# A half-batch's router chain moved into the last attention rounds, Gelus between context copies, ten rounding copies on POOL, and a softmax written with tanh

## The chip, the cores and the metric

The kernel runs on the eight cores of one Trainium2 chip. The batch of 16 sequences is split, two sequences (512 tokens) to a core; the cores exchange nothing. The time is device time in microseconds of the slowest core; the profile is one execution, traced on that core (core 5).

## The reference

The input x is 16 sequences of 256 tokens with 128 features. Three layers are added to it: a transformer block f, a retention layer r, and the block f again with the same weights. All products are in float32.

```python
x = x + 0.5 * f(layernorm(x)); x = x + r(layernorm(x)); x = x + 0.5 * f(layernorm(x))

def f(x):
    xn = rmsnorm(x, gamma1)                     # 16 heads of 64, rotary q and k
    attn_out = softmax(causal(q @ k.T / 8)) @ v @ o_w + o_b + xn
    an = rmsnorm(attn_out, gamma2)
    shared = gelu(an @ sh_w1 + sh_b1) @ sh_w2 + sh_b2
    aff = softmax(an @ router_w + router_b)     # 31 experts
    gates = aff where it is one of the 3 largest, else 0
    routed = sum_e gates[e] * (gelu(an @ re_w1[e] + re_b1[e]) @ re_w2[e] + re_b2[e])
    return shared + routed + an + attn_out      # every expert is computed
```

## The kernel before, in words

Each engine has a program of its own, written out by hand; semaphores (`Signal`, with `at(layer, n)` for the n-th event of a layer) order them. An engine executes in order, so a wait holds all that is behind it. A float32 product is made of three steps of a rounded form (`product`): high weights by high activations, low by high, high by low; "triple" below means these three. A tensor is split by a rounding copy (high, `actH` or `gated` even) and a subtraction (low).

The block f runs twice: as layer FFN0 (the first pass, some 5 to 166 us of the span) and FFN1 (the second pass, 211 us to the end). A core's two sequences are the first and the second half, g = 0 and 1.

- **Attention** (`attention`) has 16 units u (half, pair of heads) in rounds. In a round PE adds masks and makes scores (L972, L981, into `scores`), DVE takes maxima (L1448, L1449), ACT exponentials with sums (L736, into `G`), DVE reciprocals (L1443), POOL normalises (L585). Three rounds later PE transposes the probabilities into `transposes` (L995), ACT copies them to `PT` (L720), PE makes the context in a bank (L1008, L1009), ACT copies it to `C` (L730). The output product (L954) follows pair by pair. Rounds 16 to 18 are the tail, without new scores. `transposed` makes zT, the router's input (L929), `high_part` (L699) and `low_part` (L1377) split it.
- **Router** (`router`, `route_step` 0 to 11): PE's logits, then on DVE bias (0), maximum (1), subtraction (2); ACT's exponential (L754); on DVE sum (3, L1506), reciprocal (4, L1508), scaling (5, L1510), top three (6 to 8), gates and their split (9 to 11). `gates_transposed` and a copy (L1529) bring them to `gates`. The first half's chain is DVE's `routing`, the second half's is spread over the expert loop.
- **Experts** (`experts`) have 64 items e: per half the shared expert (k = 0) and 31 experts. Per item: PE's first triple (`expert_in`, L923, 8 items ahead in the loop, through three PSUM places), ACT's Gelu into `V` (`hidden`, L790), PE's spread of the gate over partitions (`spread`, L1115), DVE's gating (L1544), the rounding copy (ACT L805 where `high_by_act(e)`, else POOL L607), the subtraction (DVE L1548, or POOL L612 where `low_by_pool(e)`), and PE's second triple (`expert_out`, L1124). `spread(e)` waits for the gating two spreads back. Before the second half's z can be made, ACT squares its attention output (`squares`, L748), behind DVE's sum with the residual (`attended`, L1471) and ahead of DVE's `mean_square` (L1476), POOL's reciprocal root (`rsqrt`, L538) and DVE's normalising (L1481).

The first pass also splits the expert and retention weights as they arrive (ACT `high_weights`, DVE and POOL `low_weights`), between the items of its rounds and loops.

Of the kernel before, what the change touches and what calls it, by code (L numbers as in the profile page):

```python
# [23 lines left out]
ACT = mybir.ActivationFunctionType  # L24
# [25 lines left out]
UNITS = CB * HP  # L50
# [75 lines left out]
LAST_PAIR, POST_Z, POST_ROUTER = OUT_AT + 1, UNITS, UNITS + 1  # L126
# [57 lines left out]
def build(nc, x_in, ins, out):  # L184
    ctx = ExitStack()
    with ctx:
# [141 lines left out]
        high_by_act = lambda e: e % 4 != 3  # L328
        low_by_pool = lambda e: e > 3 and e % 3 == 1
# [50 lines left out]
        rt_step = signal("rt_step", 12 * CB)  # L380
        g_ready, gT_acc, gT_out = signal("g_ready", CB), signal("gT_acc", CB), signal("gT_out", CB)
# [131 lines left out]
        def _(pool):  # L513
# [62 lines left out]
            def attention(layer):  # L576
                for u in range(UNITS + 1):
                    if u >= 1:
# [14 lines left out]
                    if u == LAST_PAIR + 1:  # L593
                        rsqrt(layer, 1, 0)
# [95 lines left out]
        def _(act):  # L690
# [60 lines left out]
            def router_exp(layer, g):  # L751
                w = slots_of[g]
                act.wait_ge(lg_sub.sem, lg_sub.at(layer, g + 1))
                act.activation(ex[:, w, :], lg[:, w, :], ACT.Exp).then_inc(lg_exp.sem, 1)  # L754

            def attention(layer):
                for u in range(UNITS + LAG + 1):
# [5 lines left out]
                    if u == UNITS + 1:  # L763
                        router_exp(layer, 0)
# [6 lines left out]
                    if u == LAST_PAIR + 1:  # L771
                        squares(layer, 0)
                    if layer == FFN0 and 1 <= u <= len(STREAM):
                        high_weights(STREAM[u - 1])
                    if u == 0:
                        high_part(layer, 0, 1, col("g1"))
                    if u < UNITS:
                        exponentials(layer, u)
# [3 lines left out]
                    if u == POST_Z:  # L782
                        high_part(layer, 1, 0, col("g2"))
# [9 lines left out]
            def hidden_high(layer, e):  # L793
# [3 lines left out]
                if e == 0:  # L797
                    act.wait_ge(o_acc.sem, o_acc.at(layer, CB))
# [15 lines left out]
            def experts(layer):  # L814
                for e in range(ALL_ITEMS):
# [7 lines left out]
                    if e == ROUTE_EXP_AFTER:  # L823
                        router_exp(layer, 1)
# [92 lines left out]
        def _(pe):  # L917
# [106 lines left out]
            def attention(layer):  # L1024
                for u in range(UNITS + LAG):
# [39 lines left out]
                    if u == POST_Z:  # L1065
                        transposed(layer, 1, 0)
                    if u == POST_ROUTER:
                        if layer == FFN0:
                            for wait in last_lows(SMALL_WEIGHTS):
                                pe.wait_ge(*wait)  # L1070
                        router(layer, 0)

# [8 lines left out]
                if layer == FFN0:  # L1081
                    for wait in last_lows(SMALL_WEIGHTS + STREAM):
                        pe.wait_ge(*wait)
                expert_in(layer, 0)
                pe.wait_ge(lg_sub.sem, lg_sub.at(layer, 1))
                expert_in(layer, 1)
                pe.wait_ge(c_out.sem, c_out.at(layer, UNITS - 1))
                output(layer, 1, HP - 2, HP - 1)
                expert_in(layer, 2)
                gates_transposed(layer, 0)  # L1090
                pe.wait_ge(c_out.sem, c_out.at(layer, UNITS))
                output(layer, 1, HP - 1, HP)
                expert_in(layer, 3)
                spread(layer, 1)
                spread(layer, 2)
                for e in range(4, AHEAD):
                    expert_in(layer, e)

# [39 lines left out]
            def experts(layer):  # L1138
# [3 lines left out]
                spread_next = 3  # L1142
# [182 lines left out]
        def _(dve):  # L1325
# [113 lines left out]
            def attention(layer):  # L1439
                for u in range(UNITS + 1):  # L1440
# [16 lines left out]
                    if u == UNITS - 1:  # L1457
                        attended_normed(layer, 0)
                    if layer == FFN0 and u == 1:
# [307 lines left out]
```

## Time and profile before

| what | value |
|---|---|
| median of 3 runs (lowest, highest) | 361.82 us (361.76, 362.09) |
| the profiled execution, its span | 362.23 us, 360.4 us |
| spans of the eight cores | 358.0 to 360.4 us |
| granted TensorE clock, mean by core | 0.980 to 0.993 of full speed |
| PE, weight loads | 321.6 us (89%), 277.6 us (77%) |
| DVE, ACT, POOL | 283.3 us (79%), 266.8 us (74%), 227.0 us (63%) |

Busy shares are means over stages with different limits; products overlap each other, so a full PE record is not its peak. Times in rows are in us from the start of the span.

### The profile page before, as it was taken

How to read it: one execution, taken by the hardware profiler on the slowest of the kernel's cores; microseconds unless marked ns; L12 is line 12 of the kernel's file. 1: busy time of each engine (PE TensorE's matmuls, PEld its weight loads, DVE VectorE, ACT ScalarE, POOL GpSimd, SP SyncE). 2: the span in 40 equal slices, each digit the busy share in tenths (PEclk: the TensorE clock that was granted, in tenths of full speed). 3: DMA queues.
4: the chain of work that ended last, by engine and by line, in shares of the span. 5: the costliest groups of instructions: out<-in, count | busy, mean ns of one | idle time of the engine just before them, and what ended most of it. 6: DMA issues, size and time to landing. Idle time of an engine off the chain costs nothing.

```text
span 360.4 us, 7652 instructions; the slowest of 8 cores (358.0 to 360.4 us)
## 1 busy us (share of the span) xinstructions
PE 321.6 (89%) x2616; PEld 277.6 (77%) x2616; DVE 283.3 (79%) x769; ACT 266.8 (74%) x737; POOL 227.0 (63%) x319
## 2 busy tenths in 40 slices
PE   0698689899899899998998889799999999899995
PEld 0576467678688899997787788577878787899994
DVE  3789999977558798997799667899985547697885
ACT  2658898868778988773666667598995877888882
POOL 1377799999815777383247663479999643345442
PEclk9999999999999999999999999899999999999998
DMA  7820391012600000000000000000000000000000
GB/s 150 227 82 4 91 310 40 0 32 80 168 12 0 2 2 2 0 4 0 3 0 0 2 3 0 2 1 2 0 3 3 0 2 2 1 3 1 16 0 16
DMA packets 8774, 11.37 MB, mean 32 GB/s; under 512 B 1440, under 2 KB 6432, under 8 KB 8608
## 3 DMA queue, kind: packets, MB, share of 16 engines
q1 hardware_dynamic: 8736, 10.88, 10.8%
q8 instruction: 21, 0.34, 0.4%
q14 instruction: 17, 0.14, 0.1%
HBM read 10.62 MB, written 0.26 MB: 30 GB/s over the span
## 4 chain that ended last, share of the span: by engine, by line
PE 41%; DVE 21%; POOL 16%; ACT 11%; issue 8%; DMA 1%; SPq 0%; POOLq 0%; DVEq 0%; ACTq 0%
POOL G L585 8%; PE scores L923 7%; POOL E L544 5%; PE transposes L1124 4%; PE bank L923 4%; PE bank L954 4%; PE transposes L923 4%; PE bank L1124 3%; PE scores L1115 3%; PE scores L981 3%; DVE V L1544 3%; DVE gated L1548 2%; PE transposes L995 2%; PE bank L1008 2%; ACT V L790 2%
## 5 line engine op out<-in xcount | busy, mean ns | idle before, releaser
L585 POOL TENSOR_SCALAR G<-G,rinv 128x128 f32<-128x128 f32 (+1 forms) x128 | 68.9, 555 | 2.8 <-DVE rinv L1443 2.8
L736 ACT ACTIVATE G<-scores,negm 128x128 f32<-128x128 f32 (+1 forms) x128 | 52.4, 425 | 14.1 <-DVE negm L1449 14.0
L544 POOL TENSOR_TENSOR E<-E 128x512 f32<-128x512 f32 x34 | 45.4, 1334 | 23.1 <-DVE E L1436 13.6
L1544 DVE TENSOR_TENSOR V<-V,scores 128x256 f32<-128x256 f32 x124 | 50.4, 414 | 11.0 <-PE scores L1115 8.9
L1548 DVE TENSOR_TENSOR gated<-V,gated 128x256 fp32r<-128x256 f32 x88 | 49.9, 570 | 0.3 <-ACT gated L805 0.3
L607 POOL TENSOR_SCALAR gated<-V 128x256 fp32r<-128x256 f32 x32 | 15.8, 493 | 50.4 <-DVE V L1544 50.2
L790 ACT ACTIVATE V<-scores,c_cols 128x256 f32<-128x256 f32 x86 | 40.3, 475 | 9.3 <-PE scores L923 7.7
L805 ACT ACTIVATE gated<-V 128x256 fp32r<-128x256 f32 x96 | 39.6, 414 | 8.3 <-DVE V L1544 8.3
L1115 PE MATMUL scores<-gates,sel 128*128 128x256 f32 x124 | 35.7, 295 | 3.2 <-DVE V L1544 2.8
L1124 PE MATMUL transposes<-gated,hi_rew 128*128 128x256 f32 x124 | 33.1, 289 | 0.8 <-POOL gated L612 0.8
L995 PE MATMUL transposes<-c_identf,G 128*128 128x128 f32 x192 | 27.0, 277 | 6.4 <-POOL G L585 4.8
L612 POOL TENSOR_TENSOR gated<-V,gated 128x256 fp32r<-128x256 f32 x40 | 32.4, 820 | 0.0
L1124 PE MATMUL bank<-gated,hi_rew 128*128 128x256 f32 x124 | 31.3, 287 | 1.0 <-POOL gated L612 1.0
L981 PE MATMUL scores<-E 64*128 64x128 f32 x384 | 30.7, 294 | 0.0
L981 PEld LDWEIGHTS scores<-E 64*128 64x128 f32 x384 | 24.5, 191 | 5.9 <-issue 5.9
L995 PEld LDWEIGHTS transposes<-c_identf,G 128*128 128x128 f32 x192 | 21.1, 141 | 10.2 <-POOL G L585 8.5
L720 ACT ACTIVATE PT<-transposes 128x768 f32<-128x768 f32 x32 | 26.4, 824 | 3.0 <-PE transposes L995 2.9
L1115 PEld LDWEIGHTS scores<-gates,sel 128*128 128x128 f32 x124 | 22.9, 188 | 6.5 <-DVE V L1544 6.3
L736 ACT ACTIVATION_READ_ACCUMULATOR G<-scores,negm 128x1 f32 x128 | 26.8, 209 | 0.0
L923 PE MATMUL scores<-actH,hi_rew 128*128 128x256 f32 x84 | 24.4, 291 | 1.3 <-ACT V L790 0.9
L1124 PEld LDWEIGHTS transposes<-gated,hi_rew 128*128 128x128 f32 x124 | 23.5, 189 | 1.5 <-POOL gated L612 1.5
L1124 PEld LDWEIGHTS bank<-gated,hi_rew 128*128 128x128 f32 x124 | 22.9, 189 | 1.7 <-POOL gated L612 1.6
(310 smaller groups left out, 1036.7 us busy)
## 6 DMA issues: line engine op xcount, KB each, us to landing
C<-in_rew SPq DMA_DIRECT2D x8, 256.0 KB, 5.9
E<-in_rew SPq DMA_DIRECT2D x4, 256.0 KB, 3.1
c_decay<-in_decay SPq DMA_DIRECT2D x1, 1024.0 KB, 8.9
G<-in_wv SPq DMA_DIRECT2D x1, 512.0 KB, 6.6
c_ow<-in_ow SPq DMA_DIRECT2D x1, 512.0 KB, 7.3
c_rwo<-in_rwo SPq DMA_DIRECT2D x1, 512.0 KB, 9.1
N<-in_rew SPq DMA_DIRECT2D x2, 256.0 KB, 2.6
E<-in_rwv SPq DMA_DIRECT2D x2, 256.0 KB, 5.3
```

The source lines that it names most:

```text
L544: pool.tensor_tensor(dst, dst, swapped, ALU.add).then_inc(qk_rot.sem, 1)
L585: last = pool.tensor_scalar(w, w, rinv[:, n % NPB, q, h:h + 1], 1.0, ALU.mult, ALU.mult)
L736: last = act.activation(prob[:, u % NPB, h, a:b], S[u % 2][:, h, a:b], ACT.Exp, bias=negm[:, u % 2, q, h:h + 1], accum_out=rsum[:, u % NPB ...
L790: act.activation(hsb[e % NH], h_ps(e), ACT.Gelu, bias=col("shb1") if k == 0 else col("reb1", k - 1)).then_inc(h_out.sem, 1)
L805: act.activation(gated_hi[e % PAIRS], hsb[e % NH], ACT.Copy).then_inc(hi_out_act.sem, 1)
L923: last = pe.matmul(dst, w if tok is None else y, y if tok is None else w, start=k == 0, stop=k == 2)
L981: last = pe.matmul(S[u % 2][:, h, at:at + P], qk[r, 0, q_at:q_at + P], qk[r, 1, k_at:k_at + P], start=False, stop=at == 2 * P)
L995: last = pe.transpose(pt_ps[h][:, q * P:(q + 1) * P], w[:, q * P:(q + 1) * P], W["identf"][:, :])
L1115: pe.matmul(gate_ps(e), sel[:, k - 1:k].broadcast_to((PARTS * SLOT, P)), gT[:, batch[g]], start=True, stop=True).then_inc(gb_acc.sem, 1)
L1124: last = pe.matmul(y_ps[g], weights[n][:, at:at + P], h, start=(k, j) == (0, 0), stop=(k, j) == (EXPERTS, 2))
L1544: dve.tensor_tensor(hsb[e % NH], hsb[e % NH], gate_ps(e), ALU.mult).then_inc(hg_out.sem, 1)
L1548: dve.tensor_tensor(gated_lo[e % PAIRS], hsb[e % NH], gated_hi[e % PAIRS].bitcast(F32), ALU.subtract)\
```

## The change

The same results are computed in another order, and one softmax in another form.

1. In the tail of attention PE makes zT one round earlier (`POST_Z` 15) and the first half's logits in round 16. DVE normalises z right behind the mean square; POOL's reciprocal root moves ahead of round 14's normalisation; ACT's split of zT stands ahead of the last unit's exponentials, and the exponential of the logits comes in round 16.
2. `GELU_IN_TAIL`: the first-layer triples of items 0 and 1 and their Gelus stand in rounds 17 to 19, between the probabilities and context copies. PE makes item 3's triple and the spreads 3 to 5 (`SPREAD_FIRST`) ahead of the expert loop.
3. `EARLY`: the items 0 to 9 are all rounded by POOL (before: 3 and 7, the others by ACT) and all subtracted by DVE (before: POOL had 4 and 7).
4. The second half's exponential is made from ACT's tanh, t = tanh(d/4): exp(d) = ((1 + t) / (1 - t))^2, with four operations on DVE (`power_step`). The chain starts one item earlier, its sum three items later (item 18), and the gates are transposed at item 23 instead of 20.

```diff
-LAST_PAIR, POST_Z, POST_ROUTER = OUT_AT + 1, UNITS, UNITS + 1
+LAST_PAIR, POST_Z, POST_ROUTER = OUT_AT + 1, UNITS - 1, UNITS
-ROUTE_Z, ROUTE_LOGITS, ROUTE_GT = 3, 6, 20
-ROUTE_LOW, ROUTE_GT_OUT = 8, 25
-ROUTE_STEPS = {11 + i: i for i in range(3)}
-ROUTE_STEPS.update({15 + i: 3 + i for i in range(9)})
-ROUTE_EXP_AFTER = 17
+ROUTE_Z, ROUTE_LOGITS, ROUTE_GT = 3, 6, 23
+ROUTE_LOW, ROUTE_GT_OUT = 8, 28
+ROUTE_STEPS = {10 + i: i for i in range(3)}
+ROUTE_POWERS = {14 + i: i for i in range(4)}
+ROUTE_STEPS.update({18 + i: 3 + i for i in range(9)})
+ROUTE_TANH_AFTER = 16
+EARLY = 10
+GELU_IN_TAIL = {UNITS + 1: (0, 1), UNITS + 2: (1, 2), UNITS + 3: (2, 2)}
+SPREAD_FIRST = 6
-        high_by_act = lambda e: e % 4 != 3
-        low_by_pool = lambda e: e > 3 and e % 3 == 1
+        high_by_act = lambda e: e >= EARLY and e % 4 != 3
+        low_by_pool = lambda e: e >= EARLY and e % 3 == 1
...
+            def router_tanh(layer):
+                w = slots_of[1]
+                act.wait_ge(lg_sub.sem, lg_sub.at(layer, 2))
+                act.activation(ex[:, w, :], lg[:, w, :], ACT.Tanh, scale=0.25).then_inc(lg_exp.sem, 1)
...
+                    if u > UNITS:
+                        for e in range(GELU_IN_TAIL[u][0], GELU_IN_TAIL[u][1]):
+                            hidden(layer, e)
...
+            def power_step(layer, i):
+                e_, d = ex[:, slots_of[1], :], lg[:, slots_of[1], :]
+                if i == 0:
+                    dve.wait_ge(lg_exp.sem, lg_exp.at(layer, 2))
+                    dve.tensor_scalar(d, e_, -1.0, 1.0, ALU.mult, ALU.add).then_inc(pw_step.sem, 1)
+                else:
+                    dve.wait_ge(pw_step.sem, pw_step.at(layer, i))
+                    if i == 1:
+                        dve.reciprocal(d, d).then_inc(pw_step.sem, 1)
+                    elif i == 2:
+                        dve.scalar_tensor_tensor(out=e_, in0=e_, scalar=1.0, in1=d, op0=ALU.add, op1=ALU.mult)\
+                            .then_inc(pw_step.sem, 1)
+                    else:
+                        dve.tensor_tensor(e_, e_, e_, ALU.mult).then_inc(pw_step.sem, 1)
```

**The end of attention.** ACT's rows in the second pass, before, behind the last unit's exponentials: `actH` is the copy of the router's input, `PT` and `C` are the copies of probabilities and context, `E` is the exponential of the logits, `V` a Gelu, `N` the squares.

```order
L699 ACTIVATE actH<-scores,c_cols 128x256
L720 ACTIVATE PT<-transposes 128x768
L730 ACTIVATE C<-bank,c_cols 128x256
L754 ACTIVATE E<-E 128x62
L720 ACTIVATE PT<-transposes 128x768
L730 ACTIVATE C<-bank,c_cols 128x256 x2
L790 ACT_TABLE_LOAD
L790 ACTIVATE V<-scores,c_cols 128x256 x2
L790 ACTIVATE V<-transposes,c_cols 128x256
L748 ACTIVATE N,wv<-N 128x128 x2
L790 ACTIVATE V<-scores,c_cols 128x256
```

Now, behind the last unit's exponentials (`actH` stands ahead of them):

```order
L725 ACTIVATE PT<-transposes 128x768
L735 ACTIVATE C<-bank,c_cols 128x256
L759 ACTIVATE E<-E 128x62
L725 ACTIVATE PT<-transposes 128x768
L735 ACTIVATE C<-bank,c_cols 128x256
L803 ACT_TABLE_LOAD
L803 ACTIVATE V<-scores,c_cols 128x256
L725 ACTIVATE PT<-transposes 128x768
L735 ACTIVATE C<-bank,c_cols 128x256
L803 ACTIVATE V<-scores,c_cols 128x256
L735 ACTIVATE C<-bank,c_cols 128x256
L803 ACTIVATE V<-transposes,c_cols 128x256
```

The copy of the router's input stood behind the last unit's exponentials; the logits' exponential came one probabilities copy later; the table load and the first two Gelus now stand between the last copies. The squares follow behind the third Gelu as before.

PE's rows behind the last context product, before: `hi_shw` is item 0, `hi_rew` are the experts (items 1 and 2), `c_ow` the output product, `c_identf,g` the gates' transposition.

```order
L923 MATMUL scores<-actH,hi_shw 128x256
L923 MATMUL scores<-actH,lo_shw 128x256
L923 MATMUL scores<-actL,hi_shw 128x256
L923 MATMUL scores<-actH,hi_rew 128x256
L923 MATMUL scores<-actH,lo_rew 128x256
L923 MATMUL scores<-actL,hi_rew 128x256
L954 MATMUL bank<-c_ow,C 128x128 x2
L923 MATMUL transposes<-actH,hi_rew 128x256
L923 MATMUL transposes<-actH,lo_rew 128x256
L923 MATMUL transposes<-actL,hi_rew 128x256
L1021 MATMUL scores<-c_identf,g 128x128 x2
L954 MATMUL bank<-c_ow,C 128x128 x2
```

Now, behind the last context product:

```order
L967 MATMUL bank<-c_ow,C 128x128 x2
L936 MATMUL transposes<-actH,hi_rew 128x256
L936 MATMUL transposes<-actH,lo_rew 128x256
L936 MATMUL transposes<-actL,hi_rew 128x256
L936 MATMUL scores<-actH,hi_rew 128x256
L936 MATMUL scores<-actH,lo_rew 128x256
L936 MATMUL scores<-actL,hi_rew 128x256
L1034 MATMUL scores<-c_identf,g 128x128 x2
L967 MATMUL bank<-c_ow,C 128x128 x2
L1135 MATMUL scores<-gates,sel 128x256 x2
```

Items 0 and 1 are gone from here to rounds 17 and 18; item 3 has come in ahead of the gates.

**The second router.** ACT's rows in the second pass, before: `E` is the exponential, `gated` the rounding copies.

```order
L790 ACTIVATE V<-transposes,c_cols 128x256
L805 ACTIVATE gated<-V 128x256
L754 ACT_TABLE_LOAD
L754 ACTIVATE E<-E 128x62
L790 ACT_TABLE_LOAD
L790 ACTIVATE V<-scores,c_cols 128x256 x2
L805 ACTIVATE gated<-V 128x256
```

Now:

```order
L803 ACTIVATE V<-scores,c_cols 128x256
L818 ACTIVATE gated<-V 128x256
L764 ACTIVATE E<-E 128x62
L803 ACTIVATE V<-transposes,c_cols 128x256
L818 ACTIVATE gated<-V 128x256
```

The two table loads are gone; `E` is now the tanh. On DVE, before, from the subtraction of the maximum to the sum's reciprocal (`V` is a gating, `gated` a subtraction):

```order
L1503 TENSOR_TENSOR E<-E 128x62
L1544 TENSOR_TENSOR V<-V,scores 128x256
L1548 TENSOR_TENSOR gated<-V,gated 128x256
L1544 TENSOR_TENSOR V<-V,scores 128x256
L1548 TENSOR_TENSOR gated<-V,gated 128x256
L1506 TENSOR_REDUCE E<-E 128x2
L1544 TENSOR_TENSOR V<-V,scores 128x256
L1508 RECIPROCAL E<-E 128x2
```

Now, the same steps with the four operations of `power_step` (L1556 to L1565) among them:

```order
L1524 TENSOR_TENSOR E<-E 128x62
L1583 TENSOR_TENSOR V<-V,scores 128x256 x2
L1587 TENSOR_TENSOR gated<-V,gated 128x256
L1556 TENSOR_SCALAR E<-E 128x62
L1583 TENSOR_TENSOR V<-V,scores 128x256
L1587 TENSOR_TENSOR gated<-V,gated 128x256
L1560 RECIPROCAL E<-E 128x62
L1583 TENSOR_TENSOR V<-V,scores 128x256
L1562 SCALAR_TENSOR_TENSOR E<-E 128x62
L1583 TENSOR_TENSOR V<-V,scores 128x256
L1587 TENSOR_TENSOR gated<-V,gated 128x256
L1565 TENSOR_TENSOR E<-E 128x62
```

The sum, which followed two items later, now follows behind the last of these.

## Rows read from the trace of the kernel before

**Rows 1.** Busy time by stretches: length, then PE, PEld, DVE, ACT, POOL; clock, DMA.
```profile
123.00:130.00 7.00, 6.97 (x57) 6.58 (x56) 7.00 (x22) 6.18 (x18) 5.38 (x7) 1.00 0.02 5
...
300.00:306.00 6.00, 5.42 (x40) 4.61 (x38) 4.10 (x11) 3.94 (x12) 1.88 (x4) 1.00 0.01 3
...
325.00:355.00 30.00, 29.74 (x248) 29.30 (x246) 25.61 (x61) 24.36 (x61) 14.73 (x24) 1.00 0.02 6
```
**Rows 2.** PE timeline, second pass: start, length, line, operation, [idle before].
```profile
309.00 0.28 PE L923 MATMUL scores<-actH,hi_rew 128*128 128x256 f32 x1
...
311.49 0.28 PE L923 MATMUL scores<-actH,hi_rew 128*128 128x256 f32 x1
```
**Rows 3.** PE timeline, second half's router, in the first and second pass.
```profile
119.37 0.39 PE L1115 MATMUL scores<-gates,sel 128*128 128x256 f32 x1 [0.56 <-DVE V L1544]
...
120.58 0.39 PE L923 MATMUL scores<-actH,hi_rew 128*128 128x256 f32 x1 [0.46 <-ACT V L790]
...
314.19 0.38 PE L1115 MATMUL scores<-gates,sel 128*128 128x256 f32 x1 [0.53 <-DVE V L1544]
...
315.40 0.39 PE L923 MATMUL scores<-actH,hi_rew 128*128 128x256 f32 x1 [0.47 <-ACT V L790]
```
**Rows 4.** ACT timeline, second half's router, second pass.
```profile
312.00 1.28 ACT L754 ACT_TABLE_LOAD   x1
313.30 0.26 ACT L754 ACTIVATE E<-E 128x62 f32<-128x62 f32 x1
313.57 1.28 ACT L790 ACT_TABLE_LOAD   x1
```
**Rows 5.** DVE timeline, the same place.
```profile
313.59 0.22 DVE L1506 TENSOR_REDUCE E<-E 128x2 f32<-128x62 f32 x1 [1.51 <-ACT E L754]
```
**Rows 6.** ACT timeline, end of attention and first Gelus, second pass.
```profile
290.00 0.48 ACT L730 ACTIVATE C<-bank,c_cols 128x256 f32<-128x256 f32 x1
...
291.94 0.81 ACT L720 ACTIVATE PT<-transposes 128x768 f32<-128x768 f32 x1
...
294.31 0.48 ACT L730 ACTIVATE C<-bank,c_cols 128x256 f32<-128x256 f32 x1 [1.06 <-PE bank L1009]
...
294.80 1.28 ACT L790 ACT_TABLE_LOAD   x1
...
296.10 0.84 ACT L790 ACTIVATE V<-scores,c_cols 128x256 f32<-128x256 f32 x2
...
297.20 0.31 ACT L748 ACTIVATE N<-N 128x128 f32<-128x128 f32 x1
```
**Rows 7.** DVE timeline, second half's sum and first gating, second pass.
```profile
296.74 0.42 DVE L1471 TENSOR_TENSOR N<-bank,N 128x256 f32<-128x256 f32 x1
...
298.01 0.42 DVE L1544 TENSOR_TENSOR V<-V,scores 128x256 f32<-128x256 f32 x1
```
**Rows 8.** PE timeline, last context and last output product, second pass.
```profile
293.39 0.66 PE L1008 MATMUL bank<-PT,V 128*64 128x256 f32 x4
...
296.02 0.61 PE L954 MATMUL bank<-c_ow,C 128*128 128x128 f32 x4
```
**Rows 9.** Timeline of all engines around 305 us.
```profile
305.11 1.60 POOL L612 TENSOR_TENSOR gated<-V,gated 128x256 fp32r<-128x256 f32 x2
...
305.13 0.99 DVE L1548 TENSOR_TENSOR gated<-V,gated 128x256 fp32r<-128x256 f32 x1
...
305.89 0.39 PE L1124 MATMUL transposes<-gated,hi_rew 128*128 128x256 f32 x1 [0.25 <-POOL gated L612]
```
**Rows 10.** Timeline of all engines around 304.5 us.
```profile
304.46 0.42 DVE L1548 TENSOR_TENSOR gated<-V,gated 128x256 fp32r<-128x256 f32 x1
...
304.63 0.52 POOL L607 TENSOR_SCALAR gated<-V 128x256 fp32r<-128x256 f32 x1 [2.22 <-DVE V L1544]
```
**Rows 11.** DVE timeline, reciprocal and scaling in the second router.
```profile
314.05 0.16 DVE L1508 RECIPROCAL E<-E 128x2 f32<-128x2 f32 x1
...
314.78 0.22 DVE L1510 TENSOR_TENSOR aff<-E 128x62 f32<-128x62 f32 x1
```

More of the change, by code:

```diff
@@ L577, in attention @@
                 for u in range(UNITS + 1):
+                    if u == LAST_PAIR + 1:
+                        rsqrt(layer, 1, 0)
                     if u >= 1:
@@ L772, in attention @@
                         squares(layer, 0)
+                    if u == UNITS:
+                        router_exp(layer)
                     if layer == FFN0 and 1 <= u <= len(STREAM):
@@ L776, in attention @@
                         high_part(layer, 0, 1, col("g1"))
+                    if u == POST_Z:
+                        high_part(layer, 1, 0, col("g2"))
                     if u < UNITS:
@@ L814, in experts @@
             def experts(layer):
-                for e in range(ALL_ITEMS):
+                for e in range(GELU_IN_TAIL[UNITS + 2][1], ALL_ITEMS):
                     hidden(layer, e)
@@ L822, in experts @@
                         high_part(layer, 1, 1, col("g2"))
-                    if e == ROUTE_EXP_AFTER:
-                        router_exp(layer, 1)
+                    if e == ROUTE_TANH_AFTER:
+                        router_tanh(layer)
                     if layer == FFN0 and e in RET_HIGH_AFTER:
@@ L1064, in attention @@
                         output(layer, 0, 0, HP)
[L1065 to L1071, printed above, removed]
                     if u == LAST_PAIR + 1:
@@ L1079, in attention @@
                         output(layer, 1, u - LAG - 2 - HP, u - LAG - 1 - HP)
-                context(layer, UNITS - 1)
[L1081 to L1086, printed above, removed]
+                    if u == POST_Z:
+                        pe.wait_ge(p_exp.sem, p_exp.at(layer, UNITS - 1))
+                        transposed(layer, 1, 0)
+                    if u == POST_ROUTER:
+                        if layer == FFN0:
+                            for wait in last_lows(SMALL_WEIGHTS):
+                                pe.wait_ge(*wait)
+                        router(layer, 0)
+                    if u == POST_ROUTER + 1:
+                        expert_in(layer, 0)
+                    if u == POST_ROUTER + 2:
+                        if layer == FFN0:
+                            for wait in last_lows(REW1):
+                                pe.wait_ge(*wait)
+                        pe.wait_ge(lg_sub.sem, lg_sub.at(layer, 1))
+                        expert_in(layer, 1)
+                context(layer, UNITS - 1)
                 pe.wait_ge(c_out.sem, c_out.at(layer, UNITS - 1))
@@ L1089, in attention @@
                 expert_in(layer, 2)
+                expert_in(layer, 3)
                 gates_transposed(layer, 0)
@@ L1097, in attention @@
                     expert_in(layer, e)
+                    if e - 1 < SPREAD_FIRST:
+                        spread(layer, e - 1)
+                if layer == FFN0:
+                    for wait in last_lows(STREAM):
+                        pe.wait_ge(*wait)
             def expert_in(layer, e):
@@ L1456, in attention @@
                         mean_square(layer, 0)
-                    if u == UNITS - 1:
                         attended_normed(layer, 0)
+                    if u == POST_Z:
+                        low_part(layer, 1, 0, col("g2"))
                     if layer == FFN0 and u == 1:
@@ L1531, in routing @@
             def routing(layer):
-                low_part(layer, 1, 0, col("g2"))
                 for i in range(12):
@@ L1566, in experts @@
                         low_part(layer, 1, 1, col("g2"))
+                    if e in ROUTE_POWERS:
+                        power_step(layer, ROUTE_POWERS[e])
                     if e in ROUTE_STEPS:
```

23 lines of the change are left out of this document (10 added, 13 removed).

## The prediction

> **What bounds the kernel now.** I read the busy times by stretches of the span first. In 325 to 355 us, deep in the second pass's experts, PE is busy 29.74 of 30 us and DVE 25.61 [rows 1]: PE sets the pace there. The PE timeline gives that pace: the first product of one item starts at 309.00 and that of the item three later at 311.49 [rows 2], 0.83 us per item. Only stretches in which PE waits can be shortened. In 300 to 306 PE's record is 5.42 of 6 us [rows 1]. Next I read what PE's rows say of their waits. In the second router's stretch PE stands 0.53 us for a gating of DVE and 0.47 us for a Gelu of ACT, and in the first pass 0.56 and 0.46 us [rows 3]. The ACT timeline shows the cause: a table load of 1.28 us, an exponential of 0.26 us and a second load of 1.28 us, 2.85 us in a row in which no Gelu runs [rows 4]. DVE stands 1.51 us on it at its sum over the exponentials [rows 5], and its gatings are queued behind.
>
> At the start of the experts two things end together. ACT copies the last context out (294.31), loads the Gelu table (294.80), makes three Gelus and starts the squares at 297.20 [rows 6]; DVE's sum that the squares need starts at 296.74 and takes 0.42 us [rows 7], so it too ends at 297.16. After the squares come the mean square and the first gating, at 298.01 [rows 7].
>
> **A: up to the squares.** The load and two Gelus move up into the last rounds, so ACT's branch ends early and DVE's alone counts. That branch hangs on PE: last context product at 293.39, last output product at 296.02 [rows 8], 2.63 us with the first-layer products of items 0 to 2 and the gates' transposition between. Item 0's and item 1's triples now stand ahead of the last context, item 3's stands behind it: one triple less (three steps of 0.12) and about 0.2 us of restarts, 0.55 us. Against this the last context product comes later. It waits for ACT's copy of the last probabilities, at 291.94 now. In the changed order ACT makes the previous context copy (290.00 now [rows 6]; some 0.2 us later, since the exponentials of the last unit stand behind the copy of the router's input and the first exponential on the logits waits for DVE), then the load of 1.28, then a Gelu of 0.37 (half the 0.84 of a pair, which overlap a little [rows 6]): 290.20 + 0.48 + 1.28 + 0.37 = 292.33, so 0.4 us late. One copy behind it, PE sees 0.3 us of it. Sum: 0.55 earlier, 0.3 later: I take 0.25 us earlier. Bounds: 0.4 us later if the whole delay goes through and nothing else helps, 0.5 us earlier if it is hidden.
>
> The other moves into the rounds cost nothing in my sum: the router's products and z's transposition fill PE where it waits for a probabilities copy, DVE's normalising stands where DVE waits for sums of exponentials. POOL's reciprocal root moves ahead of one normalisation; if that cover failed, one unit's normalisation would be 0.7 us later.
>
> **B: items 1 to 15.** Ten rounding copies go to POOL, eight of them from ACT. POOL's low parts of items 4 and 7 go to DVE. Before, PE stood for the first of these: POOL ran two in 1.60 us, PE idled 0.25 us for it at 305.89, and DVE's own subtraction beside them took 0.99 us [rows 9] instead of 0.42 [rows 10]. New waits come too: PE now issues spreads 3 to 5 before the loop, and the reciprocal root of the second half stands behind POOL's copy of item 1, which holds DVE's normalising and so the gating of item 3 and spread 5. I walk this with the rows' durations. Squares at 296.95; gating of item 1 at 297.7 (as far behind the squares as now [rows 6, 7]); POOL's copy of it, 0.51, to 298.6, the reciprocal root (about the 0.7 of a POOL operation) to 299.3, DVE's two normalisings to 299.9, the gating of item 3 (0.42) to 300.3. So spread 3 goes at 298.3, spread 5 at 300.55 and item 8's first product at 301.0, later than now. From there PE has seven items of 0.83, two bias products, z's transposition and the router (some 1.1 together) and three short waits for gatings, 0.45 in all: item 15 at 308.35 against 309.00 [rows 2]. Of these 0.65 us, 0.25 is A, so B is 0.4 in the second pass. In the first pass POOL and DVE also split weights beside it; I take 0.3. Bounds: nothing, and 0.8 us (the idle in 300 to 306 [rows 1], 0.58, plus two restarts of 0.1).
>
> **C: the second softmax by tanh.** Both loads go; the tanh is one more operation of the exponential's shape, 0.26 us [rows 4], with no load ahead of it in the instruction rows of the change. PE loses its two waits: 0.53 + 0.47 and 0.56 + 0.46 [rows 3], and about 0.1 for each restart, whose first product takes 0.39 instead of 0.28 [rows 2, 3]: 1.2 us per pass. Bounds 1.0 (idle alone) and 1.35 (with the whole step to the next product).
>
> By the Trainium skill (ScalarE: Activation LUTs, What ACT_TABLE_LOAD costs) a switch is a load of 1283 ns plus a drain of some 1380 ns, so four removed switches would free 10.6 us of ACT. The trace agrees on the load; no drain shows: the load at 313.57 starts 0.01 us after the exponential ends [rows 4]. Either way the sum goes by PE's waits.
>
> **D: DVE's new work.** Four operations on 128x62 are added per pass. The trace has a two-input one at 0.22 us; the reciprocal stands there only on 128x2, at 0.16 [rows 11]. A 62 wide reciprocal lies between 0.16 and some 0.5 us (a little over the 0.42 of a 256-wide operation [rows 10]); nearest is 0.22. Together 0.9 us. In the second pass DVE has (30 - 25.61) / 36 items = 0.12 us to spare per item [rows 1], so over the four items 0.5 is hidden and 0.4 is not; DVE may run up to two items ahead, which absorbs a little: 0.3 us. In the first pass DVE is busy 7.00 of 7 us in 123 to 130 [rows 1], so nearly all of it counts; some of the idle of 1.51 us is given back to it: 0.7 us. Bounds: nothing, and 1.3 us (0.9 with a slow reciprocal, and step 0, which now comes one item earlier and may wait for the router's products).
>
> **Sum.** Second pass -0.25 - 0.4 - 1.2 + 0.3 = -1.55; first pass -0.25 - 0.3 - 1.2 + 0.7 = -1.05. Together -2.6 us. The profiled execution took 362.23 us (its span of 360.4 and 1.8 around it), 0.41 above the median of 361.82; the difference carries over: 361.82 - 2.6 = **359.2 us**. Everything after the first pass starts earlier by what that pass gains, since its start hangs on that pass's last results. All bounds one way: 2 x (-0.5 - 0.8 - 1.35) = -5.3, 356.5; the other way: 2 x (0.4 - 1.0 + 1.3) = +1.4, 363.2.
>
> **Rivals.**
> - *All waits close.* A, B and C at their better bounds, D nothing: down to 356.5, likelier 357.5. For it: DVE loses a 1.51 us idle and could use it for the new steps. Against: it is full in 123 to 130.
> - *DVE takes the gap.* D at 1.3 in both passes: 2 x (-0.25 - 0.35 - 1.2 + 1.3) = -1.0, 360.8. For it: 7.00 of 7 us; against: 25.61 of 30 later on.
> - *The late copy goes through.* A at +0.4, B nothing, D 0.6: 2 x (0.4 - 1.2 + 0.6) = -0.4, 361.4, no change. For it: ACT has the load between two copies that PE waits for; against: the last round of PE has other work ahead of the context.
> - *Slower: POOL's copies block DVE's subtractions.* DVE now makes all ten subtractions of items 0 to 9 beside ten POOL copies. If each subtraction waited out a copy (0.52 [rows 10]), DVE would need two operations of about 0.33 in issue and some 0.45 more, 1.1 us per item against PE's 0.83: 0.28 x 10 = 2.8 us per pass, 361.82 + 2 x (2.8 - 1.3) = 364.8. It decides from a mean block of about 0.3 us: 0.17 is PE's slack, and 0.13 x 20 eats the 2.6. Against: where the two overlap now, DVE's subtraction takes 0.42 and POOL's copy 0.52 [rows 10]; only POOL's two-input operations stretch it, to 0.99 [rows 9].
>
> The Trainium skill (SBUF — State Buffer, Who interferes with whom) says that a VectorE operation with two SBUF inputs and a GpSimd operation that reads SBUF exclude each other, whoever starts first, for the whole instruction. The 0.99 us agrees; the 0.42 agrees only as far as DVE started first there. In the new order POOL's copy may start first, which is why this rival keeps a chance.
>
> **How the numbers follow.** Forecast (358.3 to 360.2) 0.47; all waits close 0.14; DVE takes the gap 0.19; no change 0.11; slower 0.09. A measurement tells 0.2% (0.7 us) from no change. Faster 0.80, same 0.11, slower 0.09. The range from 357.2 to 361.6 leaves out half of the first rival and of no change and the slower one, about 0.2.
>
> **What would show it.** C: no table load inside the experts, and no idle of PE near 0.5 us at items 17 to 20. A: the squares start 0.25 us earlier, counted from the last scores, with the last probabilities copy 0.4 us later. B: PE idle at spreads 3 and 5, more than 1 us each; none for POOL's low parts before item 10; the subtractions of items 0 to 9 at 0.42. D: PE waits for gatings at items 20 to 26, more in the first pass. I am wrong if subtractions beside POOL's copies take 0.8 us, or if the wide reciprocal takes over 0.5.

## The result, and the profile after

The changed kernel takes 364.15 us (median of 4 executions), the kernel before, run beside it, 361.79 us. The ratio is 1.0053, 95% interval 1.0027 to 1.0079: 2.4 us slower, where 2.6 us faster was forecast. The medians, here and in the table below, count every execution, the ratios leave out those in which one die ran at a lower clock throughout; this matters for e11 alone, 362.07 us without them.

The cores come first, since this program's time is that of its slowest one. The rows give each core's span and its mean granted clock.

```profile
core 0: 362.3 us, clock 0.985
core 1: 362.0 us, clock 0.985
core 2: 361.3 us, clock 0.980
core 3: 360.4 us, clock 0.980
core 4: 356.9 us, clock 0.989
core 5: 360.5 us, clock 0.991
core 6: 356.7 us, clock 0.994
core 7: 360.2 us, clock 0.991
```

Before, the eight cores lay between 358.0 and 360.4 us. Now cores 4 and 6 are 3.5 us faster than the slowest of before, and core 0 is 2 us slower. One program and two lengths: the cores have to be compared with each other before anything is compared with the kernel before. The busy times by stretches, of cores 0 and 4, show the difference in the column of the granted clock (third from the right).

```profile
core 0: us, PE busy (x) PEld busy (x) DVE busy (x) ACT busy (x) POOL busy (x), PEclk, DMA share, GB/s
100.00:104.00 4.00, 3.00 (x23) 2.58 (x22) 1.97 (x6) 1.96 (x8) 0.94 (x3) 1.00 0.01 3
104.00:108.00 4.00, 3.14 (x17) 2.85 (x16) 3.16 (x10) 1.83 (x4) 2.69 (x5) 0.67 0.02 4
...
304.00:308.00 4.00, 4.00 (x25) 4.00 (x25) 1.10 (x3) 1.83 (x4) 0.90 (x3) 0.66 0.00 0
...
core 4: us, PE busy (x) PEld busy (x) DVE busy (x) ACT busy (x) POOL busy (x), PEclk, DMA share, GB/s
100.00:104.00 4.00, 2.65 (x17) 1.92 (x15) 2.90 (x9) 2.21 (x8) 1.98 (x4) 1.00 0.00 0
104.00:108.00 4.00, 3.51 (x29) 3.51 (x30) 2.64 (x8) 1.94 (x5) 1.78 (x4) 1.00 0.02 4
...
304.00:308.00 4.00, 4.00 (x31) 3.72 (x32) 3.05 (x11) 2.06 (x5) 1.48 (x3) 1.00 0.00 0
```

On core 0 the clock falls at the start of the experts in both passes (0.67 and 0.66 of full speed, as a mean over 4 us in which part of the time is at the level of 1.2 GHz); on core 4 it does not. In the first pass cores 0, 1, 2, 5 and 7 show such a fall, in the second cores 0 to 3. The kernel before shows none there on any core (in [rows 1] 300 to 306 has 1.00). The PE timeline of core 0 shows what stands ahead of the fall, and its price:

```profile
103.43 0.39 PE L1135 MATMUL scores<-gates,sel 128*128 128x256 f32 x1 [0.92 <-DVE V L1583]
...
105.69 0.58 PE L1135 MATMUL scores<-gates,sel 128*128 128x256 f32 x1 [0.86 <-DVE V L1583]
106.07 0.41 PE L936 MATMUL scores<-actH,hi_rew 128*128 128x256 f32 x1
106.28 0.41 PE L936 MATMUL scores<-actH,lo_rew 128*128 128x256 f32 x1
...
```

These are spreads 3 and 5. Behind the second one the steps are 0.21 us apart instead of 0.12, and stay so until 108.6. To price a fall I measured each pass from the start of its last scores product to that of its last second-layer product. On core 4, which has no fall:

```profile
87.12 0.49 PE L994 MATMUL scores<-E 64*128 64x128 f32 x4
...
166.16 0.29 PE L1144 MATMUL bank<-gated,hi_rew 128*128 128x256 f32 x1
...
282.13 0.49 PE L994 MATMUL scores<-E 64*128 64x128 f32 x4
...
352.79 0.28 PE L1144 MATMUL bank<-gated,hi_rew 128*128 128x256 f32 x1
```

So 79.04 and 70.66 us. Read the same way on all cores of all kernels (us; where cores differ, lowest to highest):

| kernel | first pass | second pass | median time | ratio to the kernel before, run beside it, 95% |
|---|---|---|---|---|
| before | 77.9 to 78.0 | 71.9 to 72.6 | 361.79 | |
| changed, cores without a fall | 79.0 to 79.1 | 70.64 to 70.67 | 364.15 | 1.0053 (1.0027 to 1.0079) |
| changed, cores with a fall | 80.5 to 80.6 | 71.9 to 72.2 | | |
| e1: spreads in the loop | 77.95 to 78.01 | 69.50 to 69.55 | 358.92 | 0.9917 (0.9897 to 0.9936) |
| e2: before, early spreads | 77.9 to 78.1 | 72.4 to 72.7 | 362.17 | 1.0005 (0.9995 to 1.0015) |
| e3: weights later | 77.5 to 78.0 | 70.7, core 3 72.1 | 360.49 | 0.9958 (0.9941 to 0.9975) |
| e4: before, tanh | 79.2 to 79.4 | 70.75 to 71.1 | 361.86 | 0.9994 (0.9978 to 1.0010) |
| e5: e1 and e3 | 76.4 to 76.8 | 69.5 | 356.75 | 0.9858 (0.9838 to 0.9877) |
| e6: changed, again | 79.1 or 80.5 | 70.7, or 71.9 to 72.2 | 363.98 | 1.0045 (1.0022 to 1.0069) |
| e7: waits filled | 79.05 to 79.13 | 70.65 to 70.67 | 362.06 | 0.9991 (0.9971 to 1.0010) |
| e8: moves and copies only | 76.6 to 76.7, core 2 77.9 | 70.7 to 71.1 | 358.91 | 0.9928 (0.9907 to 0.9948) |
| e9: before, weights later | 78.6 to 79.0 | 72.55 to 72.6 | 364.04 | 1.0058 (1.0037 to 1.0079) |
| e11: before, tanh, early spreads | 79.25 to 79.4 | 70.85 to 71.1 | 362.78 | 1.0016 (0.9999 to 1.0033) |

A fall costs 1.5 us in either pass. Without it the second pass gains 1.9 us and the first loses 1.1, where gains of 1.55 and 1.05 were forecast. The two passes make 0.9 us of the 3.5 that core 4 is ahead of the slowest core of before. Another 1.5 lie ahead of the first pass's last scores, which start at 87.12 us here and anywhere from 87.24 to 88.61 on the cores of before. And 1.15 lie between the passes: core 5 of before has a fall of the clock in the retention layer, core 4 here has none. Two things are to be explained, then: the falls, and the first pass.

The first pass on core 4, waits of PE of over 0.3 us from the spreads to item 32:

```profile
115.16 0.38 PE L1135 MATMUL scores<-gates,sel 128*128 128x256 f32 x1 [0.34 <-DVE V L1583]
120.15 0.39 PE L1135 MATMUL scores<-gates,sel 128*128 128x256 f32 x1 [0.59 <-DVE V L1583]
127.31 0.39 PE L1135 MATMUL scores<-gates,sel 128*128 128x256 f32 x1 [0.69 <-DVE V L1583]
134.34 0.39 PE L1144 MATMUL transposes<-gated,hi_rew 128*128 128x256 f32 x1 [0.66 <-POOL gated L617]
```

The two waits of [rows 3] are gone, and these four stand there (the last had 0.27 us before; the later ones, of 0.31, 0.51 and 0.51 us, are those of the kernel before). The timeline of all engines of core 4 shows what DVE does there: routing step 2, the subtraction (L1524), and the last power step (L1565) stand beside POOL's subtractions for the low parts of the retention's weights (L534).

```profile
113.41 1.28 POOL L534 TENSOR_TENSOR lo_rwq<-E,hi_rwq 128x512 fp32r<-128x512 f32 x1
113.55 1.23 DVE L1524 TENSOR_TENSOR E<-E 128x62 f32<-128x62 f32 x1
...
116.51 0.53 DVE L1560 RECIPROCAL E<-E 128x62 f32<-128x62 f32 x1
...
118.22 1.47 POOL L534 TENSOR_TENSOR lo_rwk<-E,hi_rwk 128x512 fp32r<-128x512 f32 x1
118.47 1.30 DVE L1565 TENSOR_TENSOR E<-E 128x62 f32<-128x62 f32 x1
```

POOL starts first both times, and DVE's step ends 0.09 and 0.08 us behind POOL's operation. In the second pass, where POOL splits no weights, the same last power step takes 0.21 us (312.52), and the reciprocal 0.53 as here. Only the power step is added work. Routing step 2 is an old one, which the change starts one item earlier; before (core 5), it came behind POOL's first weight subtraction and took 0.49 us:

```profile
113.63 1.28 POOL L529 TENSOR_TENSOR lo_rwq<-E,hi_rwq 128x512 fp32r<-128x512 f32 x1
...
115.20 0.49 DVE L1503 TENSOR_TENSOR E<-E 128x62 f32<-128x62 f32 x1
```

**Theory 1**: PE's two new waits ahead of spreads 3 and 5 bring the clock down behind them, on most cores and in both passes. Rival 1: the falls come from another part of the change. **Theory 2**: in the first pass DVE's steps with two inputs wait out POOL's weight subtractions, and the items behind come late. Rival 2: DVE is simply full there, and the early weights would slow any routing.

### The profile page after: what moved, and what is told of

It is laid out like the page before. It is cut to its first block, busy times and chain, and to the rows that moved or that the text cites. A ratio compares the mean times of both kernels' runs of the same rounds, so it can differ in the third digit from the quotient of the medians.

```text
span 362.3 us, 7659 instructions; the slowest of 8 cores (356.7 to 362.3 us)
## 1 busy us (share of the span) xinstructions
PE 322.7 (89%) x2616; PEld 280.3 (77%) x2616; DVE 287.7 (79%) x781; ACT 258.3 (71%) x717; POOL 231.4 (64%) x331
## 4 chain that ended last, share of the span: by engine, by line
PE 45%; DVE 22%; POOL 20%; ACT 7%; issue 5%; DMA 1%; SPq 0%; POOLq 0%; DVEq 0%; ACTq 0%
POOL G L592 10%; PE scores L936 8%; POOL E L549 5%; PE transposes L1144 5%; PE bank L936 5%; PE bank L967 4%; PE transposes L936 4%; PE bank L1144 3%; PE scores L1135 3%; DVE V L1583 3%; DVE gated L1587 2%; PE scores L994 2%; PE transposes L1008 2%; PE bank L1021 2%; DVE E L1455 2%
## 5 line engine op out<-in xcount | busy, mean ns | idle before, releaser
L612 POOL TENSOR_SCALAR gated<-V 128x256 fp32r<-128x256 f32 x48 | 23.6, 492 | 60.6 <-DVE V L1583 52.8
L803 ACT ACTIVATE V<-scores,c_cols 128x256 f32<-128x256 f32 x86 | 40.4, 472 | 18.7 <-PE scores L936 17.0
L1135 PE MATMUL scores<-gates,sel 128*128 128x256 f32 x124 | 37.0, 303 | 6.8 <-DVE V L1583 6.5
L818 ACT ACTIVATE gated<-V 128x256 fp32r<-128x256 f32 x80 | 32.7, 411 | 6.0 <-DVE V L1583 5.8
L617 POOL TENSOR_TENSOR gated<-V,gated 128x256 fp32r<-128x256 f32 x36 | 28.9, 811 | 0.0
L803 ACT ACTIVATE V<-transposes,c_cols 128x256 f32<-128x256 f32 x42 | 19.8, 471 | 7.7 <-PE transposes L936 7.0
```

Of the source, the lines that this page charges most:

```text
L803: act.activation(hsb[e % NH], h_ps(e), ACT.Gelu, bias=col("shb1") if k == 0 else col("reb1", k - 1)).then_inc(h_out.sem, 1)
L818: act.activation(gated_hi[e % PAIRS], hsb[e % NH], ACT.Copy).then_inc(hi_out_act.sem, 1)
L1135: pe.matmul(gate_ps(e), sel[:, k - 1:k].broadcast_to((PARTS * SLOT, P)), gT[:, batch[g]], start=True, stop=True).then_inc(gb_acc.sem, 1)
```

## The experiments

**e1: spreads 3 to 5 in the loop again.**

```diff
-SPREAD_FIRST = 6
+SPREAD_FIRST = 3
```

> The changed kernel, but spreads 3, 4 and 5 are issued inside the item loop again, as before the change. Theory 1 (clock): in the changed kernel PE idles 0.92 us ahead of spread 3 and 0.86 us ahead of spread 5, close together, and on most cores the granted clock falls to some 0.6 of full speed (the level of 1.2 GHz) in the 4 us behind them, once per pass; a core with a fall takes 1.4 to 1.5 us longer from item 0 to the end of that pass's experts than one without. Then here no core shows a fall at the start of the experts, and the time is 364.15 - 2 x 1.5 = 361.1 us, or down to 360 if the waits themselves also shrink. Rival 1: the falls come from another part of the change or from the whole die's load; then they stay, and the time is 363.5 to 364.5 us.

Measured 358.92 us, 5.2 less than the changed kernel and 2.2 below the expected figure. No core has a fall at the start of the experts. PE's only wait of over 0.3 us from the squares to item 15 of the second pass (core 4) is this:

```profile
295.51 0.39 PE L936 MATMUL scores<-actH,hi_rew 128*128 128x256 f32 x1 [0.39 <-ACT V L803]
```

So the early spreads cost twice: 1.1 us per pass even on a core without a fall (79.04 against 78.0, and 70.66 against 69.5), and 1.5 us more where the clock falls.

**e2: early spreads alone, on the kernel before.**

```diff
                 for e in range(4, AHEAD):
                     expert_in(layer, e)
+                    if e - 1 < 6:
+                        spread(layer, e - 1)
...
-                spread_next = 3
+                spread_next = 6
```

> The kernel before, with spreads 3 to 5 issued ahead of the item loop and nothing else changed. Theory 1 (clock): PE gets two waits for gatings close together there, of about 0.9 us each, and the granted clock falls to some 0.6 behind them on most cores; with a fall per pass (1.5 us each) and the waits themselves (some 1 us per pass, as the items behind the spreads are issued later) 363 to 366 us. Rival 1 (the falls come from elsewhere): no fall at the start of the experts, and 361.8 to 363.8 us, for the waits alone.

Measured 362.17 us, no change. Theory 1 in this form missed: no fall, and no cost of the waits. The waits are there, but shorter (core 0, first pass):

```profile
102.03 0.39 PE L1117 MATMUL scores<-gates,sel 128*128 128x256 f32 x1 [0.67 <-DVE V L1546]
...
104.01 0.39 PE L1117 MATMUL scores<-gates,sel 128*128 128x256 f32 x1 [0.32 <-DVE V L1546]
```

Item 0's first second-layer product comes 1.25 us later than before, and by item 32 nothing of it is left. Counted from the last scores, spread 3 goes at 15.04 us here and at 15.11 in the changed kernel (core 4), spread 5 at 17.02 and 17.37. So the changed kernel's longer waits come from both sides: PE is there earlier, since first-layer products were moved into the rounds, and the gating of item 3 is 0.35 us later. The early spreads harm only together with the rest of the change.

**e7: the changed kernel with the two waits filled.** PE repeats products whose result nobody uses; the waits stay.

```diff
                     expert_in(layer, e)
+                    for k in range({4: 8, 6: 7}.get(e, 0)):
+                        pe.matmul(y_ps[0], sel[:, 0:1].broadcast_to((PARTS * SLOT, P)), gT[:, batch[0]],
+                                  start=True, stop=True)
                     if e - 1 < SPREAD_FIRST:
```

> The changed kernel, with PE kept busy in its two new waits: 8 products of the spread's own kind (into a bank that is free there, their result unused) ahead of spread 3 and 7 ahead of spread 5, about 0.12 us each; the waits and everything else stay. Theory 1 (idling ahead of the spreads brings the clock down): no core shows a fall at the start of the experts, each core's pass keeps the length it had on cores without a fall (79.1 us and 70.7 us from the last scores to the end), and the time is 364.15 - 2 x 1.45 = 361.2 us. Rival 1 (falls from elsewhere): falls as in the changed kernel, 364 to 364.5. If the filling comes out longer than the waits, up to 0.3 us per pass more in either case.

Measured 362.06 us, 2.1 below the changed kernel. Spreads 3 and 5 go when they went before the filling (15.1 and 17.4 us behind the first pass's last scores). PE is now busy through the place, and the clock stays up. Core 1 (the slowest) stands for all eight, which have 1.00 in every one of these stretches:

```profile
core 1: us, PE busy (x) PEld busy (x) DVE busy (x) ACT busy (x) POOL busy (x), PEclk, DMA share, GB/s
100.00:104.00 4.00, 3.93 (x30) 3.41 (x30) 2.31 (x7) 2.02 (x8) 1.28 (x3) 1.00 0.01 6
104.00:108.00 4.00, 3.98 (x33) 3.78 (x33) 2.83 (x9) 2.13 (x5) 2.36 (x5) 1.00 0.02 4
...
300.00:304.00 4.00, 3.97 (x30) 3.50 (x29) 3.75 (x12) 2.05 (x5) 2.85 (x6) 1.00 0.02 4
304.00:308.00 4.00, 3.98 (x34) 3.78 (x33) 2.41 (x8) 2.37 (x6) 1.82 (x4) 1.00 0.00 0
```

All eight cores have the lengths of the changed kernel's cores without a fall, to 0.1 us, in both passes. Nothing but PE's idling was taken away, and the falls are gone. One trace would not be enough, since e3 below keeps the waits and has a single fall; but the nine traces in which the two waits are missing, filled or shorter (before, e1, e2, e4, e5, e7, e8, e9, e11), have no fall in this place in 144 passes of cores, and the three with them (the changed kernel, e6, e3) have 17 in 48. So theory 1 is shown, and rival 1 falls. The time is 0.9 us above the expected 361.2, though three of the ten executions took only 359.9 to 360.2: in the traced one, of 362.0, the slowest core has a fall elsewhere, at the start of the retention stage (118.38 us between the passes instead of the 117.20 of core 0 in the changed kernel), a place where most cores of the kernel before have a shorter one.

**e6: the changed kernel once more.**

> The changed kernel once more, nothing edited. Theory 1: the falls of the clock behind spreads 3 and 5 return on at least one core of this execution in each pass, and the time is 364.1 us again, within 0.4. If falls are a chance of one execution: a profile without them, and times spread between 361 and 364.

Measured 363.98 us. Falls on cores 1, 4 and 6 in the first pass and on 1, 3, 4 and 6 in the second: other cores, the same two places. Cores that fall in both set the time.

**e3: the retention's weights split later, in the changed kernel.**

```diff
-RET_HIGH_AFTER = {12 + 6 * k: RETAINING[k] for k in range(len(RETAINING))}
-RET_LOW_AFTER = {12 + 6 * k: RETAINING[k] for k in range(len(RETAINING))}
+RET_HIGH_AFTER = {27 + 3 * k: RETAINING[k] for k in range(len(RETAINING))}
+RET_LOW_AFTER = {27 + 3 * k: RETAINING[k] for k in range(len(RETAINING))}
```

> The changed kernel, with the first pass's retention weights split at items 27, 30, 33, ... instead of 12, 18, 24, ... (both ACT's copies and POOL's subtractions). Theory 2: in the first pass DVE's routing and power steps with two inputs stand beside POOL's subtractions of these weights, 1.23 and 1.30 us instead of 0.22, and the items behind them come some 2 us late. Then both steps take about 0.22 here, the stretch from item 0's to item 32's first second-layer product in the first pass falls from 32.4 us (cores without a fall of the clock) to 30.4, and the time is 364.15 - 2 = 362.2 us, less what the later split itself costs. Rival 2: DVE is full in the first pass by its own work (the 0.9 us of added steps on an engine that had nothing to spare); then the stretch stays within 0.5 us of 32.4 and the time is 363.7 to 364.5. In either case the falls of the clock at the start of the experts stay.

Measured 360.49 us. From item 0's to item 32's first second-layer product the first pass takes 30.4 us instead of 32.4, as expected of theory 2. The last power step is short, and routing step 2, expected at 0.22 us too, takes 0.69 beside POOL's subtraction for the experts, as in the second pass (0.68) (core 4, all engines):

```profile
113.64 0.74 POOL L617 TENSOR_TENSOR gated<-V,gated 128x256 fp32r<-128x256 f32 x1
113.78 0.69 DVE L1524 TENSOR_TENSOR E<-E 128x62 f32<-128x62 f32 x1
...
118.17 0.21 DVE L1565 TENSOR_TENSOR E<-E 128x62 f32<-128x62 f32 x1
```

The edit moves ACT's copies of these weights too, and what part they have is not separated; but the waits of PE that went (those at 115.16, 120.15 and 127.31) were for DVE's gatings. The weights take back 0.75 us where they now stand, as waits of PE of 0.82, 0.79 and 0.43 us (132.62, 140.73, 143.90). One expectation missed: the falls did not stay. No core has one in the first pass and one core in the second, though spreads 3 and 5 wait 0.92 and 0.85 us as before. So the time fell by 3.7 us and not by 2: on the slowest core the first pass went from 80.5 to 77.5 us, and half of that is the fall that did not come. Why this kernel has so few is open; that a fall needs the waits is shown, that the waits always bring one is not so.

**e9: the same later weights in the kernel before.** Both lines of e3's edit, nothing else.

> The kernel before, with only the retention weights split from item 27 on. Theory 2 says that the early splits cost the changed kernel's first pass since the new steps with two inputs stand beside them; the old routing has one such step less there and an idle time of 1.5 us on DVE that takes up delays, so the later weights bring nothing here: 361.5 to 362.6 us (their 0.75 us of cost late in the pass may show). Rival 2: the early splits load DVE and POOL whatever the routing is; then the first pass gains 1.15 us here too, 360.7.

Measured 364.04 us: 2.1 us slower, worse than expected of either. The first pass is 1.0 us longer, not shorter. That holds the cost of the later place too, so the stretch ahead of it says more: from the last scores to item 21's first second-layer product (core 4), the later weights bring the old routing 0.2 us (39.8 against 40.0) and the changed one 2.5 (37.9 in e3 against 40.4). So rival 2 falls: early weights hardly slow the old routing. The rest of the loss lies on the slowest core between the passes (118.38 us again, with a fall of the clock). With the spreads in the loop the four combinations make a square, first pass in us: early weights 77.95 with the old routing and 78.0 with the change; later weights 79.0 and 76.5. The change is worth nothing with the one and 2.5 us with the other.

**e4: the tanh softmax alone, on the kernel before.** From the diff only the routing's items, the tanh and the power steps.

> The kernel before, with the second router's softmax by tanh (ACT's tanh, DVE's four steps and the later routing steps) and nothing else changed. The prediction's terms C and D alone: -1.2 + 0.3 in the second pass and -1.2 + 0.7 in the first, together -1.4: 360.4 us. Theory 2 (two-input steps beside POOL's subtractions in the first pass): -1.2 + 0.3 in the second pass, and -1.2 + 2.5 in the first, together +0.4: 362.2 us, with one or more steps of over 1 us in the first pass. Theory 1 expects no fall of the clock at the start of the experts in either pass.

Measured 361.86 us. Second pass -1.5 us, first pass +1.3: theory 2's figures (-0.9 and +1.3), with a better second pass; the 360.4 us of the prediction's own terms is missed. On core 4 the steps stand beside POOL's again, at 1.23 (115.24) and 1.30 us (120.16).

**e8: all but tanh and early spreads.** The changed kernel with spreads in the loop and the old second router.

> The changed kernel with spreads 3 to 5 in the loop and with the old second router (exponential on ACT, no power steps, the old routing items): the moves into the rounds and the ten copies on POOL alone, the prediction's terms A and B. If the parts add up (the kernel with all but the early spreads, less what the tanh alone gave: 0.0 - 1.3 in the first pass and -3.0 + 1.5 in the second), the passes take 76.65 and 71.0 us from the last scores to the end and the time is 359.1 us. Rival: the earlier start only meets the table loads of the second router sooner and PE stands longer there; then the passes keep 77.95 and 72.5 and the time is 361.9.

Measured 358.91 us, passes of 76.7 and 71.05: the parts add up, and the table loads of the second router do not eat the earlier start. Core 2 has 77.85 us in its first pass: PE stands 0.81 us for a gating at 154.52 there, for a reason that stays open. The moves and the copies on POOL (A and B) were not separated.

**e11: tanh and early spreads on the kernel before.**

> The kernel before with the tanh softmax and with spreads 3 to 5 ahead of the loop, without the moves and the copies. Early spreads alone cost nothing at the end of a pass, though item 0 came 1.25 us later. If that is since items 1 to 8 waited for DVE and POOL there anyway, they cost nothing here: 361.9 us. If the second router's wait for the table loads took the delay up, it is gone here and they cost 1.1 us in each pass: 364.1. No fall of the clock in either case (theory 1: 0.67 and 0.32 us of idle, not 0.92 and 0.86).

The passes are those of e4 to 0.1 us, and the traced execution took 361.59 us, so the early spreads cost nothing here. They are made good with and without the router's wait, which has no part in it; their cost needs the moves or the copies on POOL beside them. That items 1 to 8 wait for DVE and POOL there in any case fits, but was only argued.

**e5: spreads in the loop and weights later.** The edits of e1 and e3.

> The two single edits together: the changed kernel with spreads 3 to 5 in the item loop and with the retention weights split from item 27 on. If the two costs are separate, the later weights give here what they gave beside the early spreads (the first pass's experts 1.15 us shorter on cores without a fall), on top of 358.92: 357.8 us. If the router's wait for PE's products is what holds the first pass (0.95 us at DVE's first routing step in either kernel) and the weights' gain is hidden behind it, 358.6 to 359.

Measured 356.75 us, ratio 0.9858 (0.9838 to 0.9877), faster than both kernels and 1.05 us below the expected 357.8. The first pass gains 1.2 to 1.5 us beside e1, on most cores about 0.4 more than beside the early spreads; the cores' spans lie between 353.4 and 354.9 us.

## Why the prediction was wrong, by its steps

Times are from each pass's last scores product, core 5 of before against core 4 of after, which has no fall. The rows of after, second pass, ACT timeline:

```profile
289.10 1.28 ACT L803 ACT_TABLE_LOAD   x1
...
290.76 0.80 ACT L725 ACTIVATE PT<-transposes 128x768 f32<-128x768 f32 x1
...
295.54 0.31 ACT L753 ACTIVATE N<-N 128x128 f32<-128x128 f32 x1 [1.07 <-DVE N L1492]
...
309.52 0.24 ACT L764 ACTIVATE E<-E 128x62 f32<-128x62 f32 x1
```

and PE timeline:

```profile
292.07 0.66 PE L1021 MATMUL bank<-PT,V 128*64 128x256 f32 x4
...
296.82 0.39 PE L1135 MATMUL scores<-gates,sel 128*128 128x256 f32 x1 [0.92 <-DVE V L1583]
...
299.07 0.39 PE L1135 MATMUL scores<-gates,sel 128*128 128x256 f32 x1 [0.84 <-DVE V L1583]
...
307.08 0.28 PE L936 MATMUL scores<-actH,hi_rew 128*128 128x256 f32 x1
...
311.45 0.28 PE L936 MATMUL transposes<-actH,hi_rew 128*128 128x256 f32 x1
...
312.28 0.28 PE L936 MATMUL scores<-actH,hi_rew 128*128 128x256 f32 x1
```

- **A** was right in mechanism and too large. The last probabilities copy comes 0.36 us later than in [rows 6] (forecast 0.4) and the last context product 0.22 later than in [rows 8] (0.3). The squares stand 0.12 us earlier, not 0.25; it is DVE's sum that they wait for.
- **B**: spreads 3 and 5 come at 14.69 and 16.94 us, forecast 14.63 and 16.88; the waits are 0.92 and 0.84 us, just short of the "more than 1 us each". Item 15 comes 0.38 us earlier in the second pass (24.95 against 25.33) and 0.23 in the first, where A and B together were to give 0.65 and 0.55. The walk was nearly right. What it didn't ask was what the same items do with the spreads left in the loop: item 15 at 23.80 (e1), 1.15 us earlier still.
- **C** was right and a little small. From item 20 to item 21 PE took 2.26 us in the second pass and 2.29 in the first; now 0.83 and 0.82. That is 1.45 us per pass, over the upper bound of 1.35. The tanh takes 0.24 us with no load ahead of it.
- **D** is the mis-sized term. In the second pass the new steps cost nothing (-1.96 us in all, A, B and C make -1.8; forecast +0.3), though the four take 1.32 us there and not 0.9. In the first the term comes to 2.8 (+1.10 in all, A, B and C make -1.7), where 0.7 was forecast and 1.3 was the bound. The working took a two-input step at 0.22 us from [rows 11], rows of the second pass, and used it for the first. There POOL splits weights, and two such steps took 1.23 and 1.30: one of the four, and routing step 2, whose start one item earlier is no term of the sum (the bound of D names step 0, for another wait). e3 shows it by moving the weights away: up to item 21, 2.5 of the 2.8 us go. The reciprocal, at 0.53, lies over its bound of 0.5, which was a sign of being wrong; what of the extra 0.3 us reached PE is not shown.
- **The missing step**: B forecast both waits, and priced them as delay only. PE idle at two points 2.3 us apart can let the granted clock fall to 1.2 GHz, for 1.5 us per fall. With two falls on the slowest cores that is 3.0 us, more than any term of the sum. e1 and e7 show it.

Together, on a core with both falls: +1.10 - 1.96 + 2.97 = +2.1 us; the medians differ by 2.4.

Of the rivals, *DVE takes the gap* named the engine, though not what stretches its steps. *Slower* had the right sign by the wrong mechanism, and that its 364.8 us lies near the measured 364.15 is luck: on core 4 all 20 subtractions of the items 0 to 9, of both passes, took 0.41 to 0.43 us. Where one stands beside its item's copy, both follow the same gating, and DVE started 0.12 to 0.17 us ahead; the copy took 0.51 to 0.57 us, against 0.40 and 0.41 with no subtraction beside it.

```profile
296.68 0.42 DVE L1587 TENSOR_TENSOR gated<-V,gated 128x256 fp32r<-128x256 f32 x1
...
296.85 0.52 POOL L612 TENSOR_SCALAR gated<-V 128x256 fp32r<-128x256 f32 x1 [1.37 <-DVE V L1583]
```

The Trainium skill (SBUF — State Buffer, Who interferes with whom) says that a VectorE operation with two SBUF inputs contends with a GpSimd operation that reads SBUF. The 1.23 and 1.30 us, each ending just behind POOL's operation, agree with it. The prediction held this rule against the copies, and not against the routing and power steps, where it decided.

## What to carry to other kernels

Price a new wait of PE twice: as delay, and by the granted clock of the stretch behind it, on all cores, since the slowest core sets the time and a fall hits some of them only. A duration taken from one pass holds in another only if the same neighbours run beside it: before adding or moving an operation with two inputs on DVE, look for what POOL does at that very place. What is harmless in the kernel before (spreads issued early, weights split early) can cost 2 to 5 us beside a change, so take the parts one by one: the change with its spreads left in the loop and the weights split later is 7.4 us faster than the change as it came.

## What the runs showed of the hardware that was not expected

- The clock's fall is a matter of the core and the execution, not of the program alone: with waits alike to 0.02 us, 5 cores of 8 fell in the first pass in one execution of the changed kernel, 3 in another, and none in e3. Each fall doubled PE's steps almost (0.12 to 0.21 us) for some 3 us.
- Filling an idle PE with unused products kept the clock up and cost nothing that can be seen in the passes (79.05 to 79.13 against 79.04 to 79.09 us).
- A reciprocal on 128x62 takes 0.53 us, more than a two-input operation on 128x256 (0.42), in either pass.
